# Exponential of the attention scores in halves, and a step of its own for the last batch

### What is the reference?

```python
def reference(x, ...):                      # x: (16, 256, 64, 2)
    h = tok(...)                            # S4D-like kernel: K = 2 Re( sum_n C*B * exp(log dA * l) ), (16, 256, 256)
    h = h + attn(layernorm(h), ...)         # 16 query heads, 4 key/value heads of 16, RoPE, softmax over 256 keys
    h = h + ffn(layernorm(h), ...)          # squared-relu MLP 256 -> 128 -> 256, plus a routed part
    return h

# attn
    scores = jnp.einsum('bthd,bshd->btsh', q, k) * scale
    probs = jax.nn.softmax(scores, axis=2)
    context = jnp.einsum('btsh,bshd->bthd', probs, v).reshape(b, t, DIM)
    return context @ Wo.T + bo

# ffn
    out_shared = _sq_relu(xf @ Ws1) @ Ws2
    top_vals, top_idx = jax.lax.top_k(xf @ Wr, TOP_K)
    prob = jnp.trunc(one-hot sum of softmax(top_vals))   # not zero only where one gate is exactly 1
    out_routed = sum over experts of prob * _sq_relu(xf @ W1[e]) @ W2[e]
```

### Which lines change?

Every exponential is taken bank by bank: `exp_scores` signals after each head's bank and waits for each bank by itself, and `exponentials` works on 512 columns at a time, twice per unit; the counts of `exp_mm` and `exp_done` double. For the last batch the odd units use `max_ps` as their buffer. The ordinary steps now end at 14. What was step 15 is written out in `last_batch` with an order of its own: `t6`, `up` and `down` of batch 14 move behind the last value product, in among the finishing work of batch 15, in place of the dummy transposes (`busy`). From step 13 on, `max_scores(late, 0)` stands ahead of `values(s, 2)`. VectorE's routing choice (`choose`) is split at batch 14 instead of 15, and GpSimd has one more wait.

```diff
--- before.py
+++ after.py
@@ -63,7 +63,7 @@
 
 FILLS = ("t4a", "t4b", "qa", "ka", "t5", "wo0", "wo1", "t1", "t6", "up", "qkv0", "down", "mt", "qkv1")
 SHIFT = dict(t4a=-1, t4b=-1, qa=2, ka=2, t5=-1, wo0=-1, wo1=-1, t6=-1, t1=3, up=-1, qkv0=3, down=-1, mt=1, qkv1=3)
-STEPS = range(1, CH + 1)
+STEPS = range(1, CH - 1)
 
 
 AHEAD = (("t1", 0), ("t1", 1), ("t1", 2), ("qkv0", 0), ("qkv1", 0), ("qkv0", 1), ("qkv1", 1), ("qa", 0), ("ka", 0),
@@ -71,13 +71,18 @@
          ("qkv1", 3), ("mt", 1))
 
 
+TAIL = (("t4a", CH - 2), ("t4b", CH - 2), ("t5", CH - 2), ("wo0", CH - 2), ("wo1", CH - 2), ("t6", CH - 2),
+        ("t4a", CH - 1), ("t4b", CH - 1), ("up", CH - 2), ("wo0", CH - 1), ("wo1", CH - 1), ("down", CH - 2))
+
+
 def is_batch(b):
     return 0 <= b < CH
 
 
 def bank_table():
 
-    order = list(AHEAD) + [(name, s + SHIFT[name]) for s in STEPS for name in FILLS if is_batch(s + SHIFT[name])]
+    order = list(AHEAD) + [(name, s + SHIFT[name]) for s in STEPS for name in FILLS if is_batch(s + SHIFT[name])] \
+        + list(TAIL)
     return {f: (i % MISC, order[i - MISC] if i >= MISC else None) for i, f in enumerate(order)}
 
 
@@ -270,6 +275,9 @@
             rows = banks[B_N * t:B_N * (t + 1), k, :, 64 * t:64 * t + 64].rearrange("p h (c k e) -> p h c k e", k=2, e=2)
             return rows, slice(P - GH + k * (GH // 2), P - GH + (k + 1) * (GH // 2))
 
+        def exp_bank(b, u):
+            return max_ps if b == CH - 1 and u % 2 else exp_ps
+
         def bank(name, b):
             return misc[bank_of[name, b][0]]
 
@@ -309,7 +317,7 @@
                     return
                 src, queries, keys = parts[b % 2], q_stack[b % STACKS], k_stack[b % STACKS]
                 ready = (part0, part1, part2)[k]
-                after(sp, exp_mm, UNITS * (b - STACKS + 1))
+                after(sp, exp_mm, 2 * UNITS * (b - STACKS + 1))
                 sp.wait_ge(ready, 2 * b + 1)
                 for at in Q_SLOTS[k]:
                     sp.dma_start(queries[HD * at:HD * (at + 1)].rearrange("p n t -> p (n t)"), src[:, k, Q_PART]) \
@@ -363,7 +371,7 @@
             place_part(2, 1)
             place_part(2, 2)
             place_max(1)
-            for s in STEPS:
+            for s in range(1, CH + 1):
                 step(s)
             sp.wait_ge(stored[0], 16 * CH // 2)
             sp.wait_ge(stored[1], 16 * CH // 2 + 16)
@@ -498,19 +506,21 @@
                     pe.wait_ge(max_row[b % 2], 16 * (b // 2 + 1))
                 if (b, u) == (0, 0):
                     pe.wait_ge(max_red, 2 * (UNITS + 2))
-                after(pe, exp_done, UNITS * b + u)
+                seen = UNITS * b + u - (2 if b == CH - 1 and u > 0 else 1)
+                dst = exp_bank(b, u)
                 for n, j, i in heads_of(u):
+                    after(pe, exp_done, 2 * seen + i + 1)
                     for t in range(TT):
-                        last = pe.matmul(exp_ps[:, i, SEQ * t:SEQ * (t + 1)],
+                        last = pe.matmul(dst[:, i, SEQ * t:SEQ * (t + 1)],
                                          k_stack[b % STACKS][0:KROWS, j, P * t:P * (t + 1)],
                                          q_stack[b % STACKS][0:KROWS, n, :], start=True, stop=True)
-                last.then_inc(exp_mm, 1)
+                    last.then_inc(exp_mm, 1)
 
             def values(b, g):
 
                 if not is_batch(b):
                     return
-                pe.wait_ge(exp_done, UNITS * b + 2 * g + 2)
+                pe.wait_ge(exp_done, 2 * (UNITS * b + 2 * g + 2))
 
                 if g == 2:
                     pe.wait_ge(ctx_out[0], b + 1)
@@ -594,11 +604,28 @@
                 b = CH - 1
                 halves = lambda t: slice(P * t, P * (t + 1))
                 pe.wait_ge(max_red, 2 * UNITS * CH)
+                values(b - 1, 3)
+                exp_scores(b, 0)
+                exp_scores(b, 1)
+                fill("t4a", b - 1)
+                fill("t4b", b - 1)
+                exp_scores(b, 2)
+                exp_scores(b, 3)
+                values(b, 0)
+                exp_scores(b, 4)
+                fill("t5", b - 1)
+                exp_scores(b, 5)
+                values(b, 1)
+                exp_scores(b, 6)
+                fill("wo0", b - 1)
+                exp_scores(b, 7)
+                fill("wo1", b - 1)
+                values(b, 2)
                 values(b, 3)
-                busy(max_ps[:, 0], 5)
+                fill("t6", b - 1)
                 fill("t4a", b)
                 fill("t4b", b)
-                busy(max_ps[:, 1], 2)
+                fill("up", b - 1)
                 for t in range(TT):
                     pe.wait_ge(taken[f"t4{'ab'[t]}"], b + 1)
                     for k in range(2):
@@ -608,10 +635,13 @@
                 for t in range(TT):
                     pe.wait_ge(taken[f"t4{'ab'[t]}"], b + 1)
                     pe.wait_ge(last_ct, t + 1)
+                    other = bank_of[f"wo{t}", b][1]
+                    pe.wait_ge(taken[other[0]], other[1] + 1)
                     for k in range(2):
                         ins = pe.matmul(bank(f"wo{t}", b)[:, 0:DL], ctx_t[:, k, halves(t)], wo_sb[:, k, :],
                                         start=(k == 0), stop=(k == 1))
                     ins.then_inc(filled[f"wo{t}"], 1)
+                fill("down", b - 1)
                 for t in range(TT):
                     pe.wait_ge(taken[f"wo{t}"], b + 1)
                     for k in range(2):
@@ -659,9 +689,12 @@
                 fill("qkv0", pre)
                 fill("down", post)
                 exp_scores(s, 6)
+                if s >= CH - 3:
+                    max_scores(late, 0)
                 values(s, 2)
                 fill("mt", near)
-                max_scores(late, 0)
+                if s < CH - 3:
+                    max_scores(late, 0)
                 exp_scores(s, 7)
                 fill("qkv1", pre)
 
@@ -710,7 +743,7 @@
             values(0, 2)
             max_scores(2, 0)
             exp_scores(0, 7)
-            for s in STEPS[:-1]:
+            for s in STEPS:
                 step(s)
             last_batch()
 
@@ -844,12 +877,13 @@
             def exponentials(b, u):
                 if not is_batch(b):
                     return
-                act.wait_ge(exp_mm, UNITS * b + u + 1)
                 g, half = u // 2, u % 2
                 if half == 0:
                     after(act, pv_mm, 4 * b + g - 1)
-                act.activation(probs[g % 2][:, 2 * half:2 * half + 2, :], exp_ps[:], ACT.Exp, scale=SCALE) \
-                    .then_inc(exp_done, 1)
+                for i in range(2):
+                    act.wait_ge(exp_mm, 2 * (UNITS * b + u) + i + 1)
+                    act.activation(probs[g % 2][:, 2 * half + i, :], exp_bank(b, u)[:, i, :], ACT.Exp, scale=SCALE) \
+                        .then_inc(exp_done, 1)
 
             def take_ctx(b, half):
                 if not is_batch(b):
@@ -932,11 +966,22 @@
 
                 b = CH - 1
                 halves = lambda t: slice(P * t, P * (t + 1))
+                take_ctx(b - 1, 1)
+                for u in range(4):
+                    exponentials(b, u)
+                exponentials(b, 4)
+                take("t5", b - 1)
+                exponentials(b, 5)
+                take_ctx(b, 0)
+                exponentials(b, 6)
+                exponentials(b, 7)
                 act.wait_ge(pv_mm, 4 * b + 4)
                 act.wait_ge(filled["t4b"], b)
                 for t in range(TT):
                     act.copy(ctx_raw[:, 2:4, halves(t)], ctx_ps[:].rearrange("p (g t) -> p g t", g=2)[:, :, halves(t)]) \
                         .then_inc(ctx_out[1], 1)
+                take("t6", b - 1)
+                take("up", b - 1)
                 act.wait_ge(filled["wo1"], b)
                 for t in range(TT):
                     act.wait_ge(last_t5, t + 1)
@@ -1013,6 +1058,7 @@
                 if not is_batch(b):
                     return
                 pool.wait_ge(ag2, 2 * b + 2)
+                after(pool, rs2, 2 * b)
                 pool.tensor_tensor(var_eps[1][:], mean_var[1][b % 2][:, :, 1], eps_tile[:], ALU.add).then_inc(ve2, 1)
                 pool.wait_ge(ve2, b + 1)
                 pool.tensor_tensor(rstd2[:], var_eps[1][:], eps_pow[:], ALU.pow).then_inc(rs2, 1)
@@ -1466,8 +1512,15 @@
 
                 b = CH - 1
                 halves = lambda t: slice(P * t, P * (t + 1))
+                take("t4a", b - 1)
+                take("t4b", b - 1)
+                choose(0, b - 1)
+                take("wo0", b - 1)
+                take("wo1", b - 1)
+                statistics(b - 1, 1, ("wo0", "wo1"), st2, ag2)
                 take("t4a", b)
                 take("t4b", b)
+                square(b - 1)
                 dve.wait_ge(ag2, 2 * b)
                 for t in range(TT):
                     take(f"wo{t}", b)
@@ -1478,12 +1531,12 @@
                 dve.memset(carrier[:], 0.0)
                 for t in range(TT):
```

(7 more changed lines are left out.)

### Where does the old version spend its time?

How to read it: one execution, slowest core, us unless ns; L and a number is a source line. 1 busy time by engine, 2 the same in 40 slices (tenths; PEclk the granted TensorE clock), 3 DMA queues, 4 the chain that set the end, 5 groups by cost and what they waited for, 6 DMA issues and landing times.

```text
span 479.4 us, 10224 instructions
## 1 busy us (share of the span) xinstructions
PE 428.9 (89%) x3545; PEld 309.2 (65%) x3545; DVE 379.8 (79%) x829; ACT 286.1 (60%) x447; POOL 220.4 (46%) x404
## 2 busy tenths in 40 slices
PE   0759888997788999999999999999999999999875
PEld 0458888884653767666676766667676666656443
DVE  6999999967795878778787878878787877867245
ACT  1289888871235757656575756566575666565651
POOL 4014455525747274564547356554736556311011
PEclk9959999999999999999999999999999999999999
DMA  6990000003840314143322404332240423320011
GB/s 195 249 188 6 0 0 0 0 1 53 113 86 2 72 58 96 42 101 63 91 67 64 104 26 105 64 93 57 73 106 25 106 61 95 65 65 23 25 45 44
DMA packets 33516, 32.71 MB, mean 68 GB/s; under 512 B 4736, under 2 KB 30784, under 8 KB 33216
## 3 DMA queue, kind: packets, MB, share of 16 engines
q1 hardware_dynamic: 33024, 31.81, 27.9%
q10 hardware_dynamic: 448, 0.33, 0.7%
HBM read 5.87 MB, written 8.39 MB: 30 GB/s over the span
## 4 chain that ended last, share of the span: by engine, by line
PE 64%; DVE 20%; issue 5%; ACT 4%; DMA 3%; DVEq 1%; SPq 1%; POOL 0%; POOLq 0%
PE rest_ps L521 12%; PE exp_ps L504 11%; PE max_ps L488 10%; PE rest_ps L542 7%; PE rest_ps L574 6%; DVE region L1262 6%; DVE neg_max L1310 4%; DVE region L1254 4%; PE rest_ps L583 3%; PE rest_ps L469 3%; PE rest_ps L588 3%; PE rest_ps L565 2%; PE rest_ps L548 1%; ACT arena L851 1%; DMA k_stack<-arena 1%
## 5 line engine op out<-in xcount | busy, mean ns | idle before, releaser
L1310 DVE TENSOR_REDUCE neg_max<-max_ps 128x2 f32<-128x512 f32 x246 | 157.1, 681 | 28.5 <-PE max_ps L488 28.5
L851 ACT ACTIVATE arena<-exp_ps 128x1024 f32<-128x1024 f32 x128 | 131.4, 1026 | 79.7 <-PE exp_ps L504 79.5
L504 PE MATMUL exp_ps<-region,k_stack 99*128 99x256 bf16 x512 | 77.3, 273 | 2.2 <-ACT arena L851 1.4
L488 PE MATMUL max_ps<-k_stack,region 96*128 96x256 bf16 x492 | 75.5, 273 | 3.4 <-DMA k_stack<-arena 1.6
L521 PE MATMUL rest_ps<-arena,tokens 128*17 128x256 f32 x1024 | 67.7, 382 | 2.3 <-ACT arena L851 2.3
L992 POOL TENSOR_TENSOR region<-region 128x448 f32<-128x448 f32 x32 | 35.8, 1140 | 57.1 <-DVE region L1254 57.1
L488 PEld LDWEIGHTS max_ps<-k_stack,region 96*128 96x128 bf16 x492 | 44.1, 98 | 24.2 <-DVE neg_max L1310 5.6
L504 PEld LDWEIGHTS exp_ps<-region,k_stack 99*128 99x128 bf16 x512 | 47.0, 97 | 18.9 <-issue 4.2
L542 PE MATMUL rest_ps<-wqkv_sb,h_feat 128*128 128x392 f32 x128 | 46.9, 494 | 0.2 <-DVE tokens L1345 0.2
L1059 POOL TENSOR_TENSOR arena<-arena 128x512 bf16<-128x512 f32 x15 | 17.3, 1156 | 56.8 <-ACT arena L879 56.8
L521 PEld LDWEIGHTS rest_ps<-arena,tokens 128*17 128x17 f32 x1024 | 23.5, 96 | 28.5 <-issue 14.1
(11 more groups left out here) (198 smaller groups left out, 728.2 us busy)
## 6 DMA issues: line engine op xcount, KB each, us to landing
region<-arena SPq DMA_DIRECT2D x94, 128.0 KB, 3.4
x_keep<-arena SPq DMA_DIRECT2D x16, 256.0 KB, 2.3
out<-h_all SPq DMA_DIRECT2D x15, 256.0 KB, 2.1
k_stack<-arena SPq DMA_DIRECT2D x94, 32.0 KB, 3.0
h_all<-in_xh SPq DMA_DIRECT2D x1, 2048.0 KB, 13.4
h_all<-in_xh SPq DMA_DIRECT2D x2, 1024.0 KB, 20.3
arena<-region SPq DMA_DIRECT2D x2, 512.0 KB, 10.4
arena<-h_feat SPq DMA_DIRECT2D x1, 448.0 KB, 7.0
```

What stands on the lines that cost most here:

```text
L488: last = pe.matmul(dst[:, i, SEQ * t:SEQ * (t + 1)], q_stack[b % STACKS][0:STACK, n, P * t:P * (t + 1)], k_stack[b % STACKS][0:STACK, j, : ...
L504: last = pe.matmul(exp_ps[:, i, SEQ * t:SEQ * (t + 1)], k_stack[b % STACKS][0:KROWS, j, P * t:P * (t + 1)], q_stack[b % STACKS][0:KROWS, n ...
L851: act.activation(probs[g % 2][:, 2 * half:2 * half + 2, :], exp_ps[:], ACT.Exp, scale=SCALE) \
L1310: dve.tensor_reduce(neg_max[b % 2][:, :, i, g, c], src[:, i, :].rearrange("p (t k) -> p t k", t=TT), AX.X, ALU.max, negate=True).then_inc( ...
```

### How fast was the old version?

| | before |
|---|---|
| median time of 3 runs | 482.0 us (481.43 to 482.85) |
| the profiled execution's time | 481.79 us |
| its span | 479.4 us |
| TensorE matmul (PE) busy | 428.9 us, 89% |
| VectorE (DVE) busy | 379.8 us, 79% |
| ScalarE (ACT) busy | 286.1 us, 60% |
| GpSimd (POOL) busy | 220.4 us, 46% |
| exponentials (L851) | 128, 131.4 us |
| exponential scores (L504) | 512 matmuls, 77.3 us |
| mean granted TensorE clock | 0.988 |

### Faster or slower?

Run time went down by 1.3%.

| | before | after |
|---|---|---|
| median time | 481.79 us (481.43 to 482.85) | 476.16 us (475.65 to 478.42) |
| ratio after/before | | 0.9874, 95% interval 0.9848 to 0.9901 |
| the profiled execution's time and span | 481.79, 479.4 us | 476.56, 474.1 us |
| TensorE matmul busy | 428.9 us | 424.3 us |
| ScalarE busy | 286.1 us | 292.6 us |

The kernel became 1.2 to 1.3% faster: the quotient of the two medians is 0.988, the measured ratio 0.9874, and both lie in the interval. First the busy time by engine (PE, PEld, DVE, ACT, POOL), the granted clock and the DMA share of the kernel after, for an ordinary stretch and for the last batch's step.

What follows compares the result with a forecast made beforehand. The prediction took TensorE to bound the steady middle and ScalarE the last batch's step once two buffers were used. It summed -4.8 + 1.0 - 0.5 = -4.3 us to 477.7 us, range 475.6 to 480.4.

Steps and rivals of the forecast that it cites:

- 4.8 us for the last step: Last batch's step: ScalarE, not waiting for scores, ends the last value product at 461.1 instead of 465.87, removing 4.8 us.
- the second buffer as what removes the alternation: Last batch's step: eight rounds of 0.62 + 1.03 us alternate in one buffer; with two, ScalarE need not wait for scores.
- 1.0 us forecast for the moved work: End chain: moved work comes back, 0.3 us of the up projection showing and about 0.7 for the down projection.
- The early maxima: Between the last two ordinary steps: computing batch 15's first maxima earlier may save 0.5 us.
- The ordinary steps: nothing forecast: Steady middle: TensorE binds, ScalarE's extra 1.2 us in a step of about 20 us fits its slack; no change expected.
- The way to a slower kernel: Every score pair: second wait and release cost TensorE 0.05 us each time, 6 us, about 483.7 us; chance of slower 0.05.

### Why was the prediction right in its sum and wrong in three of its steps?

The time fell from 481.79 to 476.16 us (ratio 0.9874, 0.9848 to 0.9901), where 477.7 was forecast, in a range from 475.6 to 480.4. "The last step" is here the stretch from the first exponential scores of batch 15 to the end of its last value product, and "the end chain" all that follows.

**Main cause.** The last step fell from 17.75 to 11.01 us, because TensorE's program there was given an order with less work and no waits to speak of behind its first scores. Before, TensorE was busy for 14.48 us of it and idle for 3.27; after, busy for 10.98 and idle for 0.03. The work that left is t6, up and down of batch 14 (the transposes ahead of the MLP and its two products), 2.80 us in the chain of before; the other 0.7 us of busy time goes by estimate to the ends of pieces that nothing follows (a score pair shows 0.62 us alone and 0.44 with the next piece behind it). The idle time was 1.7 us for exponentials, 1.2 for the residual sum and the squares of batch 14's MLP, and 0.2 for its normalisation.

Taken in this sequence, of the 6.74 us, 0.78 came with exponentials bank by bank and the second buffer in the old order (16.97 us), 3.18 with moving t6, up and down behind the step (13.79), and 2.78 with spacing the remaining pieces so that next to no answer of VectorE or ScalarE is waited for (11.01). Another sequence would share them out otherwise. Each figure is from one trace; the ratios of the whole kernels to the one before, 0.9971, 0.9933 and 0.9874, are 1.4, 3.2 and 6.1 us of 482, each give or take about 1.2 us, and the three traces, from the first transposes of batch 0's features to their end, are shorter than that of the kernel before by 1.45, 3.30 and 6.12 us. The new order needs the second buffer: without it the step took 13.51 us and the kernel 478.89. The second buffer needs the new order: in the old one, from the transposes ahead of batch 14's output projection to the end, the step took 14.40 us with it and 14.43 without.

**The step that was mis-sized: 4.8 us for the last step.** The prediction took ScalarE as the new bound and gave the step 13.0 us: the first scores, 16 half exponentials and two copies at 0.586 us each (10.55), the last product and handovers. ScalarE needed 8.93 us for these 18 instructions (449.12 to 458.05), since instructions behind each other overlap: the timeline of the changed kernel has the pairs (start us, us)

```profile
449.12 1.09 ACT L885 ACTIVATE arena<-exp_ps 128x512 f32<-128x512 f32 x2 [0.36 <-PE exp_ps L514]
...
450.08 1.09 ACT L885 ACTIVATE arena<-max_ps 128x512 f32<-128x512 f32 x2
...
451.04 1.12 ACT L885 ACTIVATE arena<-exp_ps 128x512 f32<-128x512 f32 x2
```

0.96 us apart, 0.48 a half, although one half lasts 0.60. These 1.62 us are most of the 1.97 that were missing. The bound in the end was TensorE, whose pieces fill the 11.01 us without a wait, but not by much: ScalarE too was busy for 8.92 of the 8.93 us. That ScalarE would need no waits with two buffers held, in the new order.

**The step whose reason failed: the second buffer as what removes the alternation.** The prediction read the step of before as eight rounds of score pair and exponential in one buffer, gave the whole gain to the two buffers and counted the moved work only as a cost. The chain of the kernel before has four such rounds, two at the start and two at the end, and 1.7 us of TensorE's idle time went to exponentials. With the bank split and both buffers but the old order the kernel took 481.02 us, 0.9971 of the one before; TensorE was still idle for 2.89 us of the last step in four waits, 1.9 of them for VectorE, and had 2.8 us of MLP work that the buffers could not touch. The moved work, seen as a loss of 1.0 us, was also a gain of 3.18 where it had been.

**The end chain: 1.0 us forecast for the moved work, 0.93 measured** (13.53 to 14.46 us). This step held, and so did its place. From the end of the last value product to the up projection of batch 15 it took 5.94 us before (465.87 to 471.81) and 6.93 after (459.64 to 466.57); 0.18 of the difference lies ahead of the output projection (3.12 and 3.30 us), the rest behind it, where the down projection of batch 14 (0.86 us of the chain) now stands.

**The early maxima: 0.5 us of gain forecast, a loss of 0.34 measured.** The change computes the first row-maximum scores of batch 15 ahead of a value product in step 13. The sign was wrong. TensorE's place ahead of the transposed maxima was taken for free time; it lies ahead of a transfer of 2.7 us on which the next step's first scores wait. With these scores in the old place the stretch from the seventh exponential scores of batch 13 to the first of batch 14 took 4.87 us instead of 5.25, and step 14 stayed at 19.6. The time to fill was that of the transfer, behind the transpose.

**The ordinary steps: nothing forecast, nothing measured.** Eleven of them took 231.81 us before and 231.80 after, with two waits and two releases in each score pair instead of one. The way to a slower kernel, 0.05 us for each second wait, does not exist here. A half exponential takes 599 ns and a whole one 1,025, and ScalarE's busy time grew by 6.5 us over the kernel, in the ordinary steps within its slack. The Trainium skill, "ScalarE: Activation LUTs", section "What ACT_TABLE_LOAD costs", gives an activation with immediate scale and bias 186 ns and 0.833 ns a column, an estimate of 612 and 1,039 ns for the two widths, and an overlap of about 93 ns between instructions behind each other. The trace agrees within 15 ns on the lengths, and shows more overlap, some 0.12 us (0.60 less 0.48); the measurement decides.

**Not forecast:** a gain of 0.57 us in batch 0, from the first transposes of its features to those of the first ordinary step (59.93 to 59.36 us). With the exponentials bank by bank and nothing else changed it took 59.36 us too, so this gain is the split's. The chain of before has score pair, exponential and score pair in one buffer there as well; that this is what the split shortens is likely and not shown, as whole-width exponentials put back into the new kernel were measured only at a lowered clock. The kernels with the split show 59.15 to 59.38 us in that part, with any order of the last step. The gain was offset by 0.81 us of variation ahead of it.

So the sum, -4.3 us forecast and -5.3 by the spans, was near in part by luck: the last step was undersized by 1.9 us, the early maxima were wrong by 0.8 the other way, and the rest, batch 0 and the variation ahead of it among it, comes to 0.1. And had the change been the two buffers alone, to which the prediction gave its gain, the kernel would have stayed at 481.0.

### What carries over to other kernels?

When a step of a saturated pipeline loses part of its work at the end, list what its fixed order makes the busy engine wait for, not only which buffer alternates: here the split and the buffer gave 0.8 us, and together with a new order 6.7. Read those waits from the engine's own idle time and not from the chain: with the buffers in the old order the chain was away from TensorE for 4.4 us of the last step, and TensorE idle for 2.9. Independent pieces of the preceding batch belonged in the gaps of the final chain here, where they cost 0.93 us, and not in the last full step, where they cost 3.18. Before putting work "early", look at what stands behind it: 0.44 us ahead of a 2.7 us transfer delayed the transfer, and the same 0.44 us behind its start was free.

### What did the runs show of the hardware that was not expected?

Instructions of ScalarE behind each other overlap: 512 columns last 0.60 us and follow each other every 0.48 us. Whole exponentials do so too: with whole-width exponentials in the new order, those of 1,024 columns last 1.03 us and start 0.91 us apart (451.93, 452.83, 453.74). So the split costs a full ScalarE 0.05 us a unit, 0.96 against 0.91.

TensorE's granted clock can fall after a gap in one execution and stay in another with nearly the same gap. In the kernel with the bank split alone it stood at 0.50 (1.2 GHz) from 448 to 450 us, behind a stretch in which TensorE was busy for 1.04 and 1.34 of 2 us; in the kernel before it stayed at 1.00 behind 1.46 and 1.06 of 2 us, and with the second buffer in the old order behind 1.04 and 1.37 of 2 us. It lengthened three pieces by 1.63 us, more than several of the effects looked for here: the stretches of a trace are to be compared only with the clock beside them.
